# Attention maxima over two PSUM banks per operation, and one shift over two banks

**Profile.** How to read it: one execution, slowest core, us unless ns; L and a number is a source line. 1 busy time by engine, 2 the same in 40 slices (tenths; PEclk the granted TensorE clock), 3 DMA queues, 4 the chain that set the end, 5 groups by cost and what they waited for, 6 DMA issues and landing times.

```text
span 799.1 us, 22641 instructions
## 1 busy us (share of the span) xinstructions
PE 725.5 (91%) x6008; PEld 441.2 (55%) x6008; DVE 613.2 (77%) x1554; ACT 550.4 (69%) x1939; POOL 570.0 (71%) x805
## 2 busy tenths in 40 slices
PE   5849999999799999999857999999999999999997
PEld 4626777777567777777533444444444444444443
DVE  2668999999999999999838666667666666766654
ACT  2557999999799999999814655555555555555543
POOL 0327878878578778878606877788777778777786
PEclk8858999999899999999968999999999999999999
DMA  5532222222122222222026877787988777798774
GB/s 147 201 108 57 67 65 58 67 66 62 43 55 68 66 62 59 68 66 65 23 60 156 209 179 191 183 195 185 217 206 193 189 181 186 186 216 207 189 188 115
DMA packets 71556, 102.02 MB, mean 128 GB/s; under 512 B 18016, under 2 KB 54240, under 8 KB 71008
## 3 DMA queue, kind: packets, MB, share of 16 engines
q1 hardware_dynamic: 70512, 95.74, 49.5%
q10 hardware_dynamic: 1008, 5.85, 2.1%
HBM read 96.31 MB, written 5.24 MB: 127 GB/s over the span
## 4 chain that ended last, share of the span: by engine, by line
PE 42%; DVE 22%; DMA 10%; ACT 10%; issue 10%; SPq 2%; DVEq 1%; POOL 1%; ACTq 0%; POOLq 0%
DMA gates_wide<-gates_dram 6%; ACT soft L610 4%; PE ps L518 4%; PE ps L516 4%; PE ps L517 4%; DMA gates_dram<-gates_all 4%; PE ps L532 4%; PE ps L533 4%; PE ps L534 4%; DVE negmax L838 3%; PE ps L438 3%; DVE sums L822 3%; PE ps L367 2%; DVE hid L970 2%; DVE negmax L843 2%
## 5 line engine op out<-in xcount | busy, mean ns | idle before, releaser
L1132 POOL TENSOR_TENSOR hid_lo<-hid,hid_hi 128x512 f16<-128x512 f32 x256 | 293.0, 1158 | 96.6 <-ACT hid_hi L684 78.1
L684 ACT CAST hid_hi<-hid 128x512 f16<-128x512 f32 x256 | 156.5, 616 | 181.7 <-DVE hid L970 179.3
L970 DVE SCALAR_TENSOR_TENSOR hid<-ps,gates_wide 128x512 f32<-128x512 f32 x256 | 174.7, 689 | 118.9 <-PE ps L518 70.0
L610 ACT ACTIVATE soft<-ps,negmax 128x77 f32<-128x77 f32 x512 | 158.2, 336 | 8.3 <-DVE negmax L838 6.6
L1084 POOL TENSOR_TENSOR wmain<-soft,prob_g 128x512 f32<-128x512 f32 x64 | 76.1, 1189 | 78.1 <-ACT soft L610 67.5
L610 ACT ACTIVATION_READ_ACCUMULATOR soft<-ps,negmax 128x1 f32 x512 | 111.1, 217 | 0.0
L532 PE MATMUL ps<-hid_hi,values_hi 128*128 128x512 f16 x256 | 97.0, 379 | 1.4 <-POOL hid_lo L1132 1.4
L516 PE MATMUL ps<-x_hi,keys_hi 128*128 128x512 f16 x256 | 98.2, 383 | 0.1
L517 PE MATMUL ps<-x_lo,keys_hi 128*128 128x512 f16 x256 | 98.3, 384 | 0.0
L518 PE MATMUL ps<-x_hi,keys_lo 128*128 128x512 f16 x256 | 98.2, 384 | 0.0
L533 PE MATMUL ps<-hid_hi,values_lo 128*128 128x512 f16 x256 | 97.0, 379 | 0.0
(11 more groups left out here) (132 smaller groups left out, 1533.5 us busy)
## 6 DMA issues: line engine op xcount, KB each, us to landing
gates_wide<-gates_dram SPq DMA_DIRECT2D x256, 256.0 KB, 7.4
mask_in<-in_mask_BxSxS_ik SPq DMA_DIRECT2D x64, 128.0 KB, 2.1
ctxT<-in_ctx SPq DMA_DIRECT2D x64, 102.5 KB, 2.0
probT<-in_fsideT SPq DMA_DIRECT2D x64, 64.0 KB, 1.9
out<-keys_raw SPq DMA_DIRECT2D x16, 256.0 KB, 2.3
x_all<-in_x ACTq DMA_DIRECT2D x2, 1536.0 KB, 6.2
prob_g<-in_fside_BxSxS SPq DMA_DIRECT2D x64, 38.5 KB, 1.8
keys_raw<-in_L_ffn_keys ACTq DMA_DIRECT2D x1, 1024.0 KB, 5.2
```

The source lines that it names most:

```text
L610: v = act.activation(soft[:, p, h * KEYS:(h + 1) * KEYS], ps[:, bank_lg[r], (h - 4 * r) * KEYS:(h - 4 * r + 1) * KEYS], ACT.Exp, bias=negm ...
L684: act.copy(hid_hi[:, f % RING, :], hid[:, f % LAG, :]).then_inc(hhi_ready, 1)
L970: dve.scalar_tensor_tensor(hid[:, f % LAG, :], ps[:, bank_u[f % UP], :], 0.0, gates_wide[:, f, :], ALU.max, ALU.mult).then_inc(hid_ready, 1)
L1132: pool.tensor_tensor(hid_lo[:, f % RING, :], hid[:, f % LAG, :], hid_hi[:, f % RING, :], ALU.subtract).then_inc(hlo_ready, 1)
```

**Timings so far.**

| | us |
|---|---|
| time, median of 3 runs (lowest to highest) | 799.62 (799.59 to 802.47) |
| profiled execution, its time | 800.97 |
| its span in the profile | 799.1 |
| busy TensorE / VectorE / ScalarE / GpSimd | 725.5 / 613.2 / 550.4 / 570.0 |
| stretch from 120 to 360 us (attention), busy TensorE / VectorE / ScalarE / GpSimd | 231.34 / 232.27 / 230.34 / 186.99 |

**Reference program.**

```python
q, k, v = heads(layernorm(x) @ wq + bq), heads(ctx @ wk + bk), heads(ctx @ wv + bv)
logits = q @ k.T / sqrt(8) + (1 - mask) * -1e9        # [B, 16, 128, 77]
attn = softmax(logits) * group_prob[:, None]
x = x + tanh(g_xattn) * (attn @ v @ wo + bo)
xn = layernorm(x)
gate = top4(sigmoid(xn @ expert_sel.T))               # 32 experts
x = x + tanh(g_ffn) * sum_e(gate_e * relu(xn @ keys_e)) @ values_e
```

**Modification.** Each pair of maxima becomes one operation over two banks (two banks, four heads, 77 keys). Both operations of a pair wait for both banks. ScalarE's exponentials of heads 0 to 3, which waited for the maximum of bank 0 alone, wait for the maxima of banks 0 and 1. The two shift operations become one over two banks.

```diff
-        lg_done, max_ready = sems("lg_done", QUADS), sems("max_ready", 3)
+        lg_done, max_ready = sems("lg_done", QUADS), sems("max_ready", 2)
...
-                    act.wait_ge(max_ready[r], t + 1)
+                    act.wait_ge(max_ready[0], t + 1)
...
+                logits_of = lambda half: ps[:, 2 * half:2 * half + 2, 0:4 * KEYS].rearrange("p r (e k) -> p r e k", k=KEYS)
...
-                    for r in range(2):
-                        dve.wait_ge(lg_done[r], t + 1)
-                        dve.tensor_reduce(negmax[:, p, 4 * r:4 * r + 4],
-                                          heads_of(ps[:, bank_lg[r], 0:4 * KEYS]),
-                                          AX.X, ALU.max, negate=True).then_inc(max_ready[r], 1)
-                    for r in range(2, 4):
-                        dve.wait_ge(lg_done[r], t + 1)
-                        dve.tensor_reduce(negmax[:, p, 4 * r:4 * r + 4],
-                                          heads_of(ps[:, bank_lg[r], 0:4 * KEYS]),
-                                          AX.X, ALU.max, negate=True).then_inc(max_ready[2], 1)
+                    for half in range(2):
+                        for r in range(2 * half, 2 * half + 2):
+                            dve.wait_ge(lg_done[r], t + 1)
+                        dve.tensor_reduce(negmax[:, p, HALF * half:HALF * half + HALF].rearrange("p (r e) -> p r e", r=2),
+                                          logits_of(half), AX.X, ALU.max, negate=True).then_inc(max_ready[half], 1)
...
-                    dve.wait_ge(max_ready[2], (t + 1) * 2)
+                    dve.wait_ge(max_ready[1], t + 1)
                     after(dve, w_ready, t - 1)
                     after(dve, d_done, t - 1)
-                    for r in range(2, 4):
-                        v = dve.tensor_tensor(heads_of(soft[:, p, 4 * r * KEYS:4 * (r + 1) * KEYS]),
-                                              heads_of(ps[:, bank_lg[r], 0:4 * KEYS]),
-                                              negmax[:, p, 4 * r:4 * r + 4, None].broadcast_to([P, 4, KEYS]), ALU.add)
-                    v.then_inc(shifted, 1)
+                    dve.tensor_tensor(soft[:, p, HALF * KEYS:H * KEYS].rearrange("p (r e k) -> p r e k", r=2, e=4), logits_of(1),
+                                      negmax[:, p, HALF:H].rearrange("p (r e) -> p r e", r=2)[:, :, :, None].broadcast_to([P, 2, 4, KEYS]),
+                                      ALU.add).then_inc(shifted, 1)
```

**Estimate beforehand.** It took the loop closing each attention step as the bound: 1.49 + 0.79 + 0.03 + 2.45 + 0.72 + 0.04 = 5.52 us against 5.29; counted as 0.21 us over 64 steps, 13 us slower, 813 us, range 803 to 820.

**After the run.** The edit cost 1.4% of the run time.

The changed kernel takes 812.29 us (809.19 to 813.09), against 799.85 us for the kernel before on the same chip: ratio 1.0141, 95% interval [1.0107, 1.0175], so about 12 us slower. The span grew from 799.1 to 811.3 us. Nearly all of it is attention: from the first sums of a batch to the last it was 365.5 us (31.70 to 397.17 us in the trace before) and is now 376.6 us (32.05 to 408.69), 11.2 us more. TensorE's mean granted clock, 0.961 and 0.959 over the span and 0.99 of full speed from 120 to 360 us in both, does not explain it.

A forecast was written before the change was run, and what follows sets the result against it.

The forecast's parts named there:

- Merged operations of about 0.79 us, each merger worth 0.07 us of VectorE: Attention's VectorE: a merged maximum or shift lasts 0.79 us against 0.86 for a pair; three mergers save 0.2 us per step.
- Of the VectorE time saved, nothing lies in this loop: Attention step: the 0.2 us of VectorE saved per step shortens nothing in the loop of sums, maxima and exponentials.
- The loop taken for that of the kernel before: Attention step: sums, maxima, first exponential, large exponential, next sums set the 5.29 us period, which becomes about 5.52 us.
- the sum: Whole attention: a step longer by 0.21 us, over 64 steps, makes the kernel 13 us slower, 813 us.
- The small hand-over: From VectorE's merged maximum to ScalarE's first exponential: 0.03 us, so exponentials start near 307.0 us instead of 306.77.

**Why the prediction was right.**

Forecast were 813 us, with 803 to 820 us as the range, and a slowdown through one mechanism: the first exponential waits for two banks' maxima, and that wait closes the loop of a step. Measured were 812.29 us, and the runs confirm the mechanism; that the size came out so closely is in part luck.

**The main cause.** The exponentials of a batch can start only when the maximum of banks 0 and 1 is complete, about 0.90 us after it begins (308.67 to 309.57 us), where one bank's maximum lets them start after 0.59 us. The exponentials, the large exponential behind them, the sums of that batch and, in VectorE's order, the next maxima all wait for one another, so the 0.31 us lengthen the loop: it closes in 5.47 us, against 5.16 us with the first pair apart. With nothing changed but this wait, all maxima and shifts still on one bank, the kernel took 816.45 us; with the first pair of maxima alone apart again, 791.38 us; with that pair alone merged, 810.27 us; the kernel before took 799.2 us in the same session.

**Merged operations of about 0.79 us, each merger worth 0.07 us of VectorE.** Right: the merged maximum lasts 0.789 us, the merged shift 0.790, and a pair of one-bank operations 0.86. The Trainium skill, page "VectorE: DVE Perf Modes", section "The TRN2 errata — SBUF-src ops pay a fixed extra latency per instruction", says of operations that read SBUF that one large tile pays the fixed cost once and many small ones pay it each. The trace agrees that a merger saves, also where the operation reads PSUM, but less than the durations suggest: two operations of 0.471 us and one of 0.789 differ by 0.15 us, back to back the two take only 0.86, and 0.07 us is all that is left. By that rule alone the change would be faster; the measurement decides otherwise, because of where the results are awaited.

**"Of the VectorE time saved, nothing lies in this loop."** Right for the loop of the exponentials, and so for the changed kernel: the second maxima and the shift, merged on top of the first pair, left the step at 5.47 us. The first pair's own 0.07 us does lie in the loop once the exponentials wait for both banks: with the wait alone the step took 5.54 us. And saved VectorE time counts where another loop sets the step: with the two other mergers alone the kernel took 791.38 us, about 8 us less than before. In that kernel the loop of the exponentials and the loop of the logits, told next, both close at 5.16 us, and ScalarE shows no idle time in the step; which of them holds it there is not shown.

**The loop taken for that of the kernel before.** This was the inexact step. The forecast put the 1.49 us between sums and maxima into the loop, added the later start to a period of 5.29 us, and took off only 0.02 us for maxima that had been late because of the logits. Of the 1.49 us, 0.13 were such a wait: the maxima started 0.33 us after the residual addition (305.85 to 306.18 us), where 0.21 are enough in the changed kernel (308.46 to 308.67). The profile does not name this wait; it is read from these starts. Without it the distance is 1.36 us. The kernel before was held by a different loop: maxima, VectorE's work up to the attention output (`oT`), its projection on TensorE, the logits of the next batch, maxima. With the statistics of the second layer norm moved from ahead of the maxima to behind the shift, VectorE's work is the same and yet this kernel took 806.22 us against 798.16, with VectorE idle until the logits came (0.33 us in a step, and there the profile names the wait). The loop of the exponentials had 0.13 us to spare (5.16 against 5.29 us), and only 0.18 of the 0.31 us show in a plain step, where 0.23 were forecast.

**Why the sum came out anyway.** One step in four, once per turn of the program's loop, lost more: it went from 5.44 to 5.76 us. In that step the maxima start 1.66 us after the sums instead of 1.36, and VectorE's timeline of the changed kernel shows the extra spread over the small operations between them:

```profile
296.07 0.80 DVE L823 TENSOR_REDUCE sums<-soft 128x8 f32<-128x616 f32 x1 [0.58 <-ACT soft L653]
296.99 0.25 DVE L827 RECIPROCAL rsum<-sums 128x16 f32<-128x16 f32 x1
297.31 0.29 DVE L872 BATCH_NORM_STATS2 bn<-x_all  x1
297.52 0.29 DVE L834 TENSOR_TENSOR x_all<-ps,xb 128x128 f32 x1
297.73 1.50 DVE L840 TENSOR_REDUCE negmax<-ps 128x8 f32<-128x616 f32 x2
```

Before the change part of this was hidden by the wait for logits. 40 plain steps at 0.18 us and 13 longer ones at 0.32 make 11.4 us, where the forecast had 64 at 0.21; 11.2 us were measured from the first sums to the last, with the ten steps at the start, in the middle and at the end of the attention, which are not of these two kinds. So the size came out right partly by luck: the plain steps lost less than forecast, and the longer ones, which the forecast did not know of, lost more.

**The small hand-over.** The forecast had the exponentials 0.03 us behind the maximum's end, as they stood behind the end of ScalarE's copy in the kernel before. The copy's end does not hold them: with the first pair apart the first exponential starts at 309.30 us, ahead of the copy's end at 309.40. From the end of the maximum it takes 0.11 us (309.46 to 309.57), and it was 0.12 in the kernel before (306.65 to 306.77); the chain of waits puts 0.04 of it down to ScalarE's sequencer at its wait, and what the rest is stays open. So the later start was 0.31 us and not 0.23, which made up for part of the 0.13 us above. From ScalarE's large exponential to VectorE's sums the hand-over is 0.04. The Trainium skill, page "Perfetto Trace Analysis", section "DVE / Act Engine Instruction (TENSOR_ADD, Activation, etc)", says that a semaphore's propagation comes after the reported end of an operation; the trace agrees that a gap is there, and shows it unequal in the two directions.

**What to carry to other kernels.**

Merging two operations saves a little of the engine's time, but it hands over the first half of the result only at the end of the second; ask who waits for that first half, and whether this wait lies in the loop that repeats every step. Here the two mergers whose results are awaited as a whole were worth 8 us together, and the one whose first half is awaited cost 11 us. When three engines are all busy to 96 or 97%, write down each closed loop (what must end before what, through the in-order lists and back to the same operation) and add it up from the starts in the timeline: the slack of the second-longest loop, here 0.13 us, tells how much of a delay will show.

**What had not been expected of the hardware.**

VectorE loses some 0.3 us once in each turn of the program's loop, spread over three short operations (distance from sums to maxima 1.66 us instead of 1.36), and it is paid only where no other wait covers it. In the four steps at the end, which the program runs outside its loop, it does not appear (1.33 or 1.34 us). With the statistics moved behind the shift, all steps are equal, 5.46 us in the changed kernel and 5.48 us in the kernel before. The chain of waits of the changed kernel puts part of it down to VectorE's own sequencer (DVEq): between the sums and the residual addition 0.24 us in such a step (296.90 to 297.47) and 0.02 in a plain one (302.81). From the chain, the long step and then a plain one:

```profile
296.90 0.04 DVEq L204
...
297.09 0.10 DVEq L872
...
297.23 0.04 DVEq L872
...
297.41 0.06 DVEq L834
...
302.81 0.02 DVEq L833
```

Whether that is the branch, register work or fetching was not tried. Waiting for logits in two banks instead of one is not free either: from the end of `oT` to the maxima 1.74 us were needed for two banks and 1.56 for one, in the two kernels with the statistics moved, where the logits set the start. In the loop of the logits this nearly eats up what the three mergers save: in the changed kernel it adds up to 5.26 us (308.67 to 312.19, and 1.74), against 5.29 before. So the full change would have brought next to nothing even without the exponentials' wait; this is an estimate from the traces and was not run.
